# Low parts of the queries accumulated in PSUM, and reciprocals spread by transfers, in an attention and mixture-of-experts block

## The chip, the cores and the metric

The kernel runs on one core of one Trainium2 chip. The metric is the device time of one execution in microseconds; a lower time is better. Times of runs are medians of several executions; the trace is that of one profiled execution.

## The reference, cut to what matters

Input x has 32 sequences of 256 tokens with 128 features. First attention, then a feed-forward block with eight experts, each behind a layer norm and added to x:

```python
q = einsum('bld,dhk->blhk', x, Wq)                  # 16 heads of 64
latent = einsum('bld,dc->blc', x, Wkv_down)         # 32 latent columns
k, v = latent @ Wk_up, latent @ Wv_up
attn = softmax(mask(q k^T / 8))                     # causal
x = x + (attn v) Wout
out = (y * norm_g[:, None, None]).sum(axis=1)       # all 8 experts, gelu, one factor per token
```

## The kernel before, in words

One batch element (256 tokens) is one step of a loop; there are 32. Wq and Wk_up are multiplied at the start into a matrix A, so that a query has 32 columns for each head and the latents serve as keys. The 16 heads lie in four groups (NG = 4, written t) of four heads; a tile q of 128 x 4 x 256 holds all queries of a batch.

Products that need more precision are made from high and low parts in fp32r. `q_hi` is the rounded copy of the queries in PSUM and `q_lo` the rest, q - q_hi. The transfers of `stack_q` (L252 to L258, issued on SyncE, SP) put high, low and high parts below one another in `Qstack`, twelve transfers of 128 KB for a batch; the latents are stacked likewise in `Lstack`. There are three buffers for each.

A step i works on two or three batches at once. On TensorE it makes, group by group, the scores of batch i+1 by query (`scores`, L877 and L880, for the row maxima), the transposed scores of batch i (`scores_T`, L890 and L892, for the exponentials), and in t = 0 and 1 the transposed input, the latents and the queries of batch i+2 (L837, L843, L850, L859). In t = 2 it weighs the latents by the exponentials (`weigh`, L906) for groups 0 and 1; in t = 3 it projects batch i-1 (L930), transposes the maxima of batch i+1 (`transpose_max`, L937) and weighs group 2. At the end it sums the exponentials (`sums`, L917 and L922) and weighs group 3. The matrix `one_t` used there puts the sum of a head and group in a set of 8 rows of the head's 32, by group.

VectorE inverts the sums of batch i-1 (`invert_sums`, L581), takes the maxima of the scores in four groups (L564), spreads the reciprocals with four shuffles (`spread_sums`, L589) after group 0, takes the low part of the latents (`low_latents`, L540), then of the queries (`low_queries`, L546) after the maxima of group 2, and then does the residual (L595), the two parts of the maxima (L573, L575) and the normalization of batch i+3 (L533).

ScalarE copies the transposed input and the latents, takes the exponentials (L445), copies the queries twice (`high_queries`, L421: two halves to q_hi, two halves to q) between the exponentials of t = 1 and t = 2, and copies the weighed latents (L435). GpSimd masks (L320), adds blocks of exponentials (L329) and divides (L337), by multiplying the weighed latents with the spread reciprocals `rdb`.

Each engine runs its instructions in the order in which they are written; semaphores, on which one engine waits for another's count, order the engines. There is no planner. The score banks `scores_q` (PSUM) are reused from group to group, so that TensorE's scores of group t+1 wait for the maxima of group t, bank by bank. The batches 3 to 26 run in a loop on each engine, three to a turn; the others are unrolled. After the last batch the feed-forward part begins, in 16 chunks of 512 tokens (L965, L972 on TensorE; L502, L504 on ScalarE; L665 on VectorE).

## Time and profile before

| | |
|---|---|
| time, median of 3 runs | 1073.17 us (1071.52 to 1073.99) |
| span of the profiled execution | 1072.4 us |
| TensorE matmul busy | 969.7 us (90%) |
| VectorE busy | 866.7 us (81%) |
| ScalarE busy | 673.0 us (63%) |
| GpSimd busy | 550.2 us (51%) |
| SyncE's hardware queue, share of 16 DMA engines | 24.7% |

The profiled execution's own time is known as its span, 1072.4 us, 0.8 us under the median of the runs. Batches take the span's first part until about 685 us, the feed-forward part the rest. PE is TensorE, DVE VectorE, ACT ScalarE, POOL GpSimd; PEld is TensorE's load of weights, SPq the queue of SyncE. Matmuls overlap in the array, so a matmul's duration is longer than the time to the next one's start.

### The profile page before, as it was taken

To read this page: it belongs to the slowest core of one execution; us is meant where nothing else is said; L and a number is where in the kernel's file an instruction comes from. 1 tells how busy PE (TensorE), PEld (TensorE's weight loads), DVE (VectorE), ACT (ScalarE), POOL (GpSimd) and SP (SyncE) were. 2 spreads that over 40 slices of the span, in tenths; PEclk is the share of its full clock that TensorE was granted. 3 is DMA by queue.
4 is the path that set the end of the run, shared out by engine and by line. 5 is a ranking of instruction groups with operands and counts; after the bars stand their busy time and mean duration, and the time that the engine had idled before them with its cause. 6 is when DMAs were issued, how large, how long until landed. Compare 5 with 4: busy or idle time off the path is not lost. (4 is left out here: it accounts for less than half of the span.)

```text
span 1072.4 us, 25493 instructions
## 1 busy us (share of the span) xinstructions
PE 969.7 (90%) x7822; PEld 778.6 (73%) x7822; DVE 866.7 (81%) x3530; ACT 673.0 (63%) x1053; POOL 550.2 (51%) x484
## 2 busy tenths in 40 slices
PE   5589898988898888989889888899999999999998
PEld 4467677777676776777777765588888888888886
DVE  4789998889898998988889977777777777777775
ACT  3046464465464554645546545588888888888886
POOL 2148766667476675765666755733334433333340
PEclk9989998999999999999999998999999999999999
DMA  9523423425234243342342520000000000000000
GB/s 275 129 62 83 101 62 86 96 61 118 63 85 96 61 109 72 77 103 62 81 100 63 118 63 3 1 11 11 11 10 10 10 10 10 20 10 10 10 11 20
DMA packets 36755, 64.08 MB, mean 60 GB/s; under 512 B 7780, under 2 KB 22148, under 8 KB 36676
## 3 DMA queue, kind: packets, MB, share of 16 engines
q1 hardware_dynamic: 33460, 62.17, 24.7%
q10 hardware_dynamic: 3216, 1.07, 0.4%
q8 instruction: 23, 0.38, 0.2%
q14 instruction: 56, 0.46, 0.1%
HBM read 7.64 MB, written 4.19 MB: 11 GB/s over the span
## 5 line engine op out<-in xcount | busy, mean ns | idle before, releaser
L564 DVE CUSTOM_DVE_ANT_0 scores_q<-scores_q,mask 128x128 f32<-128x128 f32 x1008 | 323.3, 392 | 3.6 <-PE scores_q L877 2.6
L665 DVE TENSOR_TENSOR Qstack<-probs,Qstack 128x512 fp32r<-128x512 f32 x256 | 178.9, 700 | 88.9 <-ACT probs L504 87.5
L445 ACT ACTIVATE probs<-scores_k 128x1536 f32<-128x1536 f32 x126 | 183.2, 1454 | 71.5 <-PE scores_k L892 70.6
L972 PE MATMUL bank<-Qstack 128*128 128x512 f32 x768 | 217.5, 391 | 3.2 <-DVE Qstack L665 2.9
L320 POOL TENSOR_SCALAR_AFFINE_SELECT probs<-probs 128x512 f32<-128x512 f32 x256 | 176.3, 713 | 60.1 <-ACT probs L445 59.5
L972 PEld LDWEIGHTS bank<-Qstack 128*128 128x128 f32 x768 | 142.7, 188 | 37.6 <-issue 4.9
L502 ACT ACTIVATE Qstack<-scores_q,b_col 128x512 fp32r<-128x512 f32 x192 | 132.5, 690 | 39.9 <-PE scores_q L965 25.1
L435 ACT ACTIVATE O<-bank 128x256 f32<-128x256 f32 x128 | 45.9, 383 | 172.1 <-PE bank L906 168.8
L564 DVE DVE_READ_ACCUMULATOR2_ANT qmax<- 128x1 f32 x1024 | 141.9, 139 | 0.7
L329 POOL TENSOR_TENSOR probs<-probs 128x512 f32<-128x512 f32 x96 | 132.3, 1392 | 2.7
L504 ACT ACTIVATE probs<-scores_q,b_col 128x512 f32<-128x512 f32 x192 | 130.8, 681 | 0.0
L965 PE MATMUL scores_q<-q_hi,Qstack 128*128 128x512 f32 x384 | 122.9, 401 | 0.0
L307 POOL TENSOR_TENSOR xT_lo<-xnT,xT_hi 128x256 fp32r<-128x256 f32 x32 | 23.4, 730 | 184.3 <-ACT xnT L405 184.3
L880 PE MATMUL scores_q<-Lstack,Qstack 96*128 96x256 f32 x504 | 108.7, 309 | 2.6 <-DVE qmax L564 0.2
L906 PE MATMUL bank<-probs,latent 128*32 128x256 f32 (+1 forms) x2048 | 106.4, 338 | 1.2 <-POOL probs L320 1.0
L581 DVE RECIPROCAL rden<-bank 128x256 f32<-128x256 f32 x32 | 56.3, 1758 | 61.2 <-PE bank L922 41.0
L345 POOL TENSOR_TENSOR rms<-ms,neg_half 128x4 f32<-128x4 f32 x16 | 16.6, 1038 | 168.0 <-DVE ms L637 168.0
L347 POOL TENSOR_TENSOR ez<-euler,z 128x32 f32<-128x32 f32 x16 | 93.1, 5820 | 17.1 <-DVE z L647 17.1
L877 PEld LDWEIGHTS scores_q<-Lstack,Qstack 96*128 96x128 f32 x504 | 68.5, 196 | 41.3 <-issue 27.0
L877 PE MATMUL scores_q<-Lstack,Qstack 96*128 96x128 f32 x504 | 83.5, 289 | 15.5 <-DVE qmax L564 9.9
L880 PEld LDWEIGHTS scores_q<-Lstack,Qstack 96*128 96x128 f32 x504 | 82.0, 198 | 12.3 <-DVE qmax L564 6.4
L890 PE MATMUL scores_k<-Qstack,Lstack 98*128 98x512 f32 x252 | 86.1, 424 | 0.4 <-DMA Qstack<-m_lo 0.3
(161 smaller groups left out, 1812.3 us busy)
## 6 DMA issues: line engine op xcount, KB each, us to landing
Qstack<-q_hi SPq DMA_DIRECT2D x256, 128.0 KB, 2.4
Qstack<-q_lo SPq DMA_DIRECT2D x128, 128.0 KB, 2.3
out<-probs SPq DMA_DIRECT2D x16, 256.0 KB, 2.3
w_raw<-in_L_ffn_w SPq DMA_DIRECT2D x1, 1024.0 KB, 10.7
X<-in_L_attn_x_bld SPq DMA_DIRECT2D x1, 768.0 KB, 6.9
probs<-in_L_attn_Wq SPq DMA_DIRECT2D x1, 512.0 KB, 4.6
probs<-in_L_attn_Wout SPq DMA_DIRECT2D x1, 512.0 KB, 8.3
Qstack<-m_hi ACTq DMA_DIRECT2D x32, 16.0 KB, 2.1
```

The lines of the kernel that those rows point to most:

```text
L320: ins = pool.affine_select(out=part, in_=part, compare_op=ALU.is_ge, fill=0.0, base=0, pattern=[[0, G], [1, P]], channel_multiplier=-1)
L329: pool.tensor_tensor(blocks[:, 3 * G:4 * G, :], blocks[:, 1:2 * G:2, :], blocks[:, 2 * G:3 * G, :], ALU.add).then_inc(summed, 1)
L445: act.activation(Pr[(NG * u + t) % PR][:, 0:PG], bank[:, :, :].rearrange("p a q -> p (a q)"), ACT.Exp).then_inc(exp_done, 1)
L502: act.activation(h_hi[k % NH][:, :], up_banks[k % RU], ACT.Gelu, bias=b1_col[:, k:k + 1]).then_inc(hhi_done, 1)
L504: act.activation(hid[k % NH][:, :], up_banks[k % RU], ACT.Gelu, bias=b1_col[:, k:k + 1]).then_inc(hid_done, 1)
L564: ins = dve.tensor_tensor_reduce(part, part, late, 1.0, MASKED, ALU.add, ALU.max, qmax[:, G * t + j, min(a_, 1):min(a_, 1) + 1])
L665: dve.tensor_tensor(h_lo[k % NH], hid[k % NH], h_hi[k % NH].bitcast(F32), ALU.subtract).then_inc(hlo_done, 1)
L877: ins = pe.matmul(bank[:, 0, j * P:j * P + P], Qs[u][0:KS, h, 0:P], Ls[u][0:KS, 0:P], start=True, stop=True)
L880: ins = pe.matmul(bank[:, a_, j % 2 * L:j % 2 * L + L], Qs[u][0:KS, h, P:L], Ls[u][0:KS, :], start=True, stop=True)
L906: ins = pe.matmul(bank[C * j:C * j + C, q], Ln[u][:, s, :], p, start=(s == 0), stop=(s == 1), skip_group_check=True)
L965: ins = pe.matmul(up_banks[k % RU], ws[:, k // 2, unit], xs[u], start=(m == 0), stop=(m == 2))
L972: ins = pe.matmul(sum_banks[u][:, :], ws[:, k, :], hs[k % NH], start=(k == 0 and m == 0), stop=(k == HC - 1 and m == 2))
```

## The change

Two parts. First, the low part of the queries: the fp32 copy `q` is gone. After the high parts are copied, two matmuls with the negative identity (`queries_rest`) subtract q_hi from the queries that still lie in PSUM, and ScalarE copies the difference to q_lo. Second, the shuffles are gone: four transfers from SyncE copy the rows of the reciprocals to the four group slots, each row to four partitions; the matrix `one_t` lays the sums out so that row 4w + t holds group t.

```diff
+        neg_ident = sb("neg_ident", [P, P], F32R)
-        q = sb("q", [P, NG, L], F32)
...
+                def spread_sums(b):
+
+                    sp.wait_ge(rden_done, b + 1)
+                    for t in range(NG):
+                        sp.dma_start(rdb[:, t, :], rden[t::NG, :].unsqueeze(1).to_broadcast([P // NG, NG, L])).then_inc(rdb_in, 16)
+
...
                 def step(i, r, u, ahead):
+                    if later(i, 1):
+                        spread_sums(i - 1)
                     if ahead >= 2:
                         stack_q(i + 2, *turn(r, u, 2))
                 batches(sp, step)
+                spread_sums(B - 1)
...
                 def divide(b):
                     pool.wait_ge(o_copied, NG * b + NG)
-                    pool.wait_ge(rdb_done, b + 1)
+                    pool.wait_ge(rdb_in, 16 * NG * (b + 1))
...
-                    for dst, done in ((q_hi, q_hi_done), (q, q_copied)):
+                    for dst, ready, done in ((q_hi, q_ready, q_hi_done), (q_lo, q_rest, q_lo_done)):
                         for k in range(2):
-                            act.wait_ge(q_ready, 2 * b + k + 1)
-                            act.activation(dst[:, 2 * k:2 * k + 2, :].rearrange("p t q -> p (t q)"), banks[1 - k][:, :],
-                                           ACT.Copy).then_inc(done, 1)
+                            act.wait_ge(ready, 2 * b + k + 1)
+                            act.activation(columns(dst, k), banks[1 - k][:, :], ACT.Copy).then_inc(done, 1)
...
-                def low_queries(b):
-                    for k in range(2):
-                        dve.wait_ge(q_copied, 2 * b + k + 1)
-                        dve.tensor_tensor(q_lo[:, 2 * k:2 * k + 2, :].rearrange("p t q -> p (t q)"),
...
                 def invert_sums(b):
                     dve.wait_ge(d_ready, b + 1)
                     if later(b, 1):
-                        dve.wait_ge(rdb_done, b)
+                        dve.wait_ge(rdb_in, 16 * NG * b)
                     dve.reciprocal(rden[:, :], banks[0][:, 0:L]).then_inc(rden_done, 1)
-
-                def spread_sums(b):
-                    dve.wait_ge(rden_done, b + 1)
-                    if later(b, 1):
-                        dve.wait_ge(on_done, b)
-                    dve.sem_inc(shuffles_begun, 1)
-                    for t in range(NG):
-                        ins = dve.stream_shuffle(rdb[:, t, :], rden[:, :], [C // NG * t] * 32)
-                    ins.then_inc(rdb_done, 1)
...
+                def queries_rest(b, k):
+
+                    pe.wait_ge(q_hi_done, 2 * b + k + 1)
+                    pe.matmul(banks[1 - k][:, :], neg_ident[:, :], columns(q_hi, k), start=False, stop=True,
+                              skip_group_check=True).then_inc(q_rest, 1)
...
                 queries(1, 0)
                 pe.wait_ge(lat_lo_done, 2)
                 queries(1, 1)
+                queries_rest(1, 0)
+                queries_rest(1, 1)
                 pe.wait_ge(ones_set, 1)
                 pe.wait_ge(vo_copied, 1)
                 for t in range(NG):
                     pe.wait_ge(q_stacked[0][t], 16 * 3)
                     scores(0, t, 0)
...
                                 scores(i + 1, t, u1, (0, 1))
+                            if t == 2 and ahead >= 2:
+                                queries_rest(i + 2, 0)
+                                queries_rest(i + 2, 1)
...
-                                pe.wait_ge(q_copied, 2 * i + 5)
+                                pe.wait_ge(q_lo_done, 2 * i + 5)
```

At the start of the kernel VectorE also makes the negative identity; the two matmuls follow the queries of batches 0 and 1 there too. In a step they stand on TensorE after the first two score groups of t = 2 and ahead of the transposed scores.

## Rows read from the trace of the kernel before

**Rows 1.** Waits from 80 to 620 us: engine, line, releaser; total, times, longest (us)
```profile
PE scores_q L937 <- DVE qmax L564: 32.6, 28, 1.2
...
DVE rden L581 <- issue: 20.1, 7, 3.1
```

**Rows 2.** Timeline of VectorE, 300 to 322 us: start, us, engine, line, operation, count
```profile
301.75 1.99 DVE L546 TENSOR_TENSOR q_lo<-q,q_hi 128x512 fp32r<-128x512 f32 x2
...
309.42 1.76 DVE L581 RECIPROCAL rden<-bank 128x256 f32<-128x256 f32 x1 [1.39 <-PE bank L922]
...
313.57 0.48 DVE L589 STREAM_SHUFFLE rdb<-rden 128x256 f32<-128x256 f32 x1
...
315.16 0.42 DVE L540 TENSOR_TENSOR Lstack<-bank,Lstack 32x256 fp32r<-32x256 f32 x1
```

**Rows 3.** Timeline of TensorE, 300 to 340 us
```profile
306.33 0.28 PE L937 MATMUL scores_q<-ident,qmax 128*32 128x128 f32 x1 [1.20 <-DVE qmax L564]
...
308.52 0.83 PE L922 MATMUL bank<-probs,one_t 128*32 128x256 f32 x16
...
316.83 0.66 PE L877 MATMUL scores_q<-Lstack,Qstack 96*128 96x128 f32 x4 [0.23 <-DVE qmax L564]
...
317.94 0.63 PE L890 MATMUL scores_k<-Qstack,Lstack 98*128 98x512 f32 x2
318.40 0.39 PE L892 MATMUL scores_k<-Qstack,Lstack 98*128 98x512 f32 x1
...
325.27 0.28 PE L937 MATMUL scores_q<-ident,qmax 128*32 128x128 f32 x1 [1.20 <-DVE qmax L564]
```

**Rows 4.** Timeline of ScalarE, 300 to 322 us
```profile
314.30 0.21 ACT L410 ACTIVATE latent<-bank 128x64 f32<-128x64 f32 x1
...
316.34 1.08 ACT L421 ACTIVATE q_hi<-bank 128x512 fp32r<-128x512 f32 x2
317.29 1.11 ACT L421 ACTIVATE q<-bank 128x512 f32<-128x512 f32 x2
318.83 1.45 ACT L445 ACTIVATE probs<-scores_k 128x1536 f32<-128x1536 f32 x1 [0.44 <-PE scores_k L892]
```

**Rows 5.** SyncE's queue in that stretch, and the page's issues (us to landing)
```profile
303.77 2.42 SPq L258 DMA_DIRECT2D Qstack<-q_lo  x4
...
Qstack<-q_lo SPq DMA_DIRECT2D x128, 128.0 KB, 2.3
```

**Rows 6.** Timeline of GpSimd, 300 to 322 us
```profile
301.52 1.68 POOL L320 TENSOR_SCALAR_AFFINE_SELECT probs<-probs 128x512 f32<-128x512 f32 x2
303.17 2.92 POOL L329 TENSOR_TENSOR probs<-probs 128x512 f32<-128x512 f32 x2
306.05 1.22 POOL L320 TENSOR_SCALAR_AFFINE_SELECT probs<-probs 128x512 f32<-128x512 f32 x2
...
317.83 2.38 POOL L337 TENSOR_TENSOR On<-O,rdb 128x1024 f32<-128x1024 f32 x1
```

**Rows 7.** A loop boundary on TensorE; busy, granted clock and DMA behind it
```profile
174.69 0.43 PE L837 MATMUL bank<-ident,xn 128*128 128x128 f32 x2 [1.80 <-DVE rden L581]
...
175.00:194.00 19.00, 18.26 (x180) 15.26 (x178) 15.66 (x78) 10.00 (x16) 12.63 (x13) 0.82 0.37 85
```

**Rows 8.** Timeline of TensorE: transposed maxima in batches 0 and 29
```profile
70.71 0.37 PE L937 MATMUL scores_q<-ident,qmax 128*32 128x128 f32 x1 [2.63 <-DVE qmax L564]
...
636.44 0.39 PE L937 MATMUL scores_q<-ident,qmax 128*32 128x128 f32 x1 [3.58 <-DVE qmax L564]
```

**Rows 9.** Timeline of ScalarE, high queries of batch 1
```profile
37.07 1.08 ACT L421 ACTIVATE q_hi<-bank 128x512 fp32r<-128x512 f32 x2 [9.02 <-DMA Qstack<-q_lo]
```

**Rows 10.** Timelines of VectorE, GpSimd and TensorE at the end of attention
```profile
681.95 1.76 DVE L581 RECIPROCAL rden<-bank 128x256 f32<-128x256 f32 x1 [4.79 <-PE bank L922]
...
685.54 2.67 POOL L337 TENSOR_TENSOR On<-O,rdb 128x1024 f32<-128x1024 f32 x1 [4.57 <-issue]
...
693.39 0.93 PE L972 MATMUL bank<-Qstack 128*128 128x512 f32 x3
```

More of the change, by code:

```diff
@@ L108, in preln_block @@
         consts, zeroed = sem("consts"), sem("zeroed")
-        masks_set, ones_set, selects_begun, shuffles_begun = sem("masks_set"), sem("ones_set"), sem("selects_begun"), sem("shuffles_begun")
+        ones_set, selects_begun = sem("ones_set"), sem("selects_begun")
         k_zeroed, wT_ready, wT_copied, v_copied = sem("k_zeroed"), sem("wT_ready"), sem("wT_copied"), sem("v_copied")
@@ L117, in preln_block @@
         lat_ready, lat_hi_done, lat_lo_done = sem("lat_ready"), sem("lat_hi_done"), sem("lat_lo_done")
-        q_ready, q_hi_done, q_copied, q_lo_done = sem("q_ready"), sem("q_hi_done"), sem("q_copied"), sem("q_lo_done")
+        q_ready, q_hi_done, q_rest, q_lo_done = sem("q_ready"), sem("q_hi_done"), sem("q_rest"), sem("q_lo_done")
+        neg_ready, rdb_in = sem("neg_ready"), sem("rdb_in")
         q_stacked = [[sem(f"q_stacked{i}_{t}") for t in range(NG)] for i in range(NBUF)]
@@ L136, in batches, with columns @@
                 step(i, i // NBUF, i % NBUF, min(3, B - 1 - i))
+        def columns(t, k):
+            return t[:, 2 * k:2 * k + 2, :].rearrange("p a q -> p (a q)")
         def query_banks(b, t):
@@ L157, in preln_block @@
         NH, RU, LAG = 4, 4, 2
-        def columns(t, k):
-            return t[:, 2 * k:2 * k + 2, :].rearrange("p a q -> p (a q)")
         assert (B - 3) % NBUF == 2 and CH == 2 * L and D * 2 == L and E * 2 == H
@@ L280, in _ @@
                 pool.memset(mask[:, :], 0.0).then_inc(zeroed, 1)
-                pool.memset(one_t[:, :, :], 1.0).then_inc(zeroed, 1)
+                pool.memset(one_t[:, :, :], 0.0).then_inc(zeroed, 1)
                 pool.memset(neg_half[:, :], -0.5).then_inc(zeroed, 1)
@@ L297, in _ @@
                                    pattern=[[-1, L]], channel_multiplier=1).then_inc(consts, 1)
-                W = C // NG
-                pool.affine_select(out=one_t[:, :, :], in_=one_t[:, :, :], compare_op=ALU.is_ge, fill=0.0, base=0,
-                                   pattern=[[-W, NG], [1, C]], channel_multiplier=0).then_inc(masks_set, 1)
-                pool.wait_ge(masks_set, 1)
-                pool.affine_select(out=one_t[:, :, :], in_=one_t[:, :, :], compare_op=ALU.is_ge, fill=0.0, base=W - 1,
-                                   pattern=[[W, NG], [-1, C]], channel_multiplier=0).then_inc(consts, 1)
+                pool.affine_select(out=one_t[:, :, :].rearrange("p t (w n) -> p t w n", n=NG),
+                                   in_=one_t[:, :, :].rearrange("p t (w n) -> p t w n", n=NG),
+                                   compare_op=ALU.not_equal, fill=1.0, base=0,
+                                   pattern=[[-1, NG], [0, C // NG], [1, NG]], channel_multiplier=0).then_inc(consts, 1)
                 def low_xT(b):
@@ L706, in _ @@
                 token_stats(0, 0, 0, FIRST)
+                dve.wait_ge(consts, 1)
+                dve.tensor_scalar(neg_ident[:, :], ident[:, :], -1.0, None, ALU.mult).then_inc(neg_ready, 1)
                 dve.wait_ge(rstd_done, 1)
@@ L719, in _ @@
                 token_stats(4, 3, 2 * SQ, SQ // 2)
-                low_queries(1)
                 dve.wait_ge(rstd_done, 2)
@@ L738, in step @@
                             maxima(i + 1, t)
-                        if t == 0 and later(i, 1):
-                            spread_sums(i - 1)
                         if t == 0 and not later(i, 1):
@@ L745, in step @@
                             low_latents(i + 2, (u + 2) % NBUF)
-                        if t == 2 and ahead >= 2:
-                            low_queries(i + 2)
                         if t == 1 and ahead == 1:
@@ L772, in _ @@
                 invert_sums(B - 1)
-                spread_sums(B - 1)
                 def chunk_step(c, r, u, more):
@@ L860, in queries @@
                                             w[:, G * t:G * t + G, :].rearrange("p h c -> p (h c)"), xs[:, :],
-                                            start=(m == 0), stop=(m == 2))
+                                            start=(m == 0 and t % 2 == 0), stop=(m == 2), skip_group_check=True)
                     ins.then_inc(q_ready, 1)
+                def queries_rest(b, k):
+                    pe.wait_ge(q_hi_done, 2 * b + k + 1)
+                    pe.matmul(banks[1 - k][:, :], neg_ident[:, :], columns(q_hi, k), start=False, stop=True,
+                              skip_group_check=True).then_inc(q_rest, 1)
                 def scores(b, t, u, some=(0, 1, 2)):
@@ L1003, in _ @@
                 queries(0, 1)
+                pe.wait_ge(neg_ready, 1)
+                queries_rest(0, 0)
+                queries_rest(0, 1)
                 weights_vo()
-                pe.wait_ge(q_copied, 2)
+                pe.wait_ge(q_lo_done, 2)
                 transpose_x(1)
@@ L1017, in _ @@
                 transpose_max(0)
-                pe.wait_ge(q_copied, 4)
+                pe.wait_ge(q_lo_done, 4)
                 def step(i, r, u, ahead):
@@ L1073, in step @@
                             if ahead >= 2:
-                                pe.wait_ge(q_copied, 2 * i + 6)
+                                pe.wait_ge(q_lo_done, 2 * i + 6)
                             elif ahead:
```

6 lines of the change are left out of this document (1 added, 5 removed).

## The prediction

> **What bounds the kernel now.** I read the share of waits first, then one period of the timeline on each engine. Between 80 and 620 us the kernel repeats one period for each of its batches. TensorE waits in 28 of them, once each and 32.6 us together, for the last row maximum of VectorE before it can transpose the maxima (L937) [rows 1]. That wait is the place to look at: everything behind it on TensorE (weighing, sums of the exponentials) and the reciprocal on VectorE follows from it. Two L937 rows stand 325.27 - 306.33 = 18.94 us apart, which is the ordinary period, and both carry 1.20 us of idle [rows 3].
>
> VectorE's side of one period: `q_lo` 1.99 us (1.91 to the next start), groups of maxima, the residual and the parts of the maxima, 1.39 us of nothing, then the reciprocal at 309.42, which ends at 311.18; four shuffles from 313.57 on, the first 0.48 us long, so that the low latents start at 315.16 [rows 2]. So from reciprocal to last maximum VectorE never rests, 15.7 us; the other 3.2 us of the period are TensorE's transpose, weighing and sums. The loop is bound by VectorE for most of its length, but TensorE has only small waits beside the 1.20: 0.23 at L877 [rows 3], and tails of matmuls that the page counts as busy. TensorE is right behind.
>
> **The change, part by part, in one period.** Times are in the clock of rows 2 to 6; the reciprocal's end, 311.18, is held fixed and everything is placed after it.
>
> 1. *Shuffles leave VectorE.* 315.16 - 313.57 = 1.59 us go. What is late next is the latents: VectorE's low part waits for ScalarE, whose copy of the latents ends at 314.30 + 0.21 = 314.51 [rows 4]. So the low latents start at about 314.6 instead of 315.16: only 0.55 us are won here, and the other 1.0 us becomes VectorE idle.
> 2. *The subtraction of the low queries leaves VectorE.* 1.91 us go, all on VectorE's path, so its maxima could end 0.55 + 1.91 = 2.46 us earlier.
> 3. *Two matmuls of 128x512 are added on TensorE* after the first two score groups of t = 2. The nearest row: two score matmuls with 512 columns take 318.40 - 317.94 = 0.46 us of TensorE's time [rows 3]. They also wait for the high parts on ScalarE, which are ready at 316.34 + 1.08 = 317.42 [rows 4]. TensorE's order: its L877 group moves from 316.83 to 316.35, because the maxima of t = 1 come 0.55 us earlier and its queries hide the rest; the two L880 follow, until 317.2; first matmul to 317.43, second to about 317.73. So 0.54 us, of which some 0.08 is the wait. The transposed scores (L890) then start at 317.73 instead of 317.94: TensorE is 0.21 us ahead, all that is left of its early start. Ends for this cost: nothing, if it falls into TensorE's own waits, and 1.1 us if each of the two also has its tail waited out (0.39 us is the whole length of L892).
> 4. *ScalarE's second pair of copies waits for these matmuls.* Same size as the old pair (1.11 us against 1.08), but it can't start before 317.6 and 318.0 (old: 317.29). It ends at 318.8; the next exponential (now at 318.83) needs it and the transposed scores at 318.6. So it starts when it did: cost nothing, with no reserve. Behind it are masking, the weighing of t = 0 and 1 and the copies of O. If TensorE issues the two matmuls 0.5 us later than I place them, this exponential is 0.5 us late.
> 5. *The wait for the maxima.* With TensorE 0.21 us ahead through t = 2 and 3, the group of t = 3 is ready for VectorE at 320.9 and its maxima end at 323.6; the projection ends at 323.9. So TensorE no longer waits there: 1.20 us less idle. The period ends 0.21 + 1.20 = 1.4 us earlier, minus the residual, which now waits for the projection, not the reverse; it is done 0.6 us after the transpose and TensorE asks for it after 0.9. I take 1.36 us a period, new period 17.6. TensorE becomes the bound; of VectorE's 2.46 us some 1.1 are not used.
> 6. *The spreading by transfers.* SP has issued the last low queries by 303.77 + 2.42 = 306.2 [rows 5] and waits, so the move puts four issues ahead of the next stack on SP's queue: 4 x 0.61 = 2.4 us from 311.2 to 313.7, well before the high queries are ready at 317.42. Landing after 2.3 us [rows 5], so the sums are spread at 316.0. GpSimd divides at 317.83 [rows 6]: 1.8 us of cover, and cost nothing. The old rows are runs of 4 KB to a partition; these are 128 runs of 1 KB, and no row shows them. From below 2.3 us for all four, from above four times 2.3 us in a row behind the issues, 11.6 us.
>
> For the last point, what the skill says stands apart: the Trainium skill, DMA: Bandwidth & Descriptors, section Why small descriptors are slow (HBM only), says transfers within SBUF don't pay for small runs. By that rule the landing is like that of the 4 KB rows and the upper bound is out of reach; no run here shows it yet.
>
> GpSimd: a pair of selects takes 1.68 us while VectorE subtracts the queries, and 1.22 at 306.05 [rows 6]. If the shorter value holds everywhere, its chain behind the exponential (selects, two sums 2.92, selects) ends 0.5 us earlier. The period above needs the last selects some 1.4 us earlier: the early start of their exponential is 0.2, the selects give 0.45, and TensorE has 1.25 us in hand, since it came to the last part of the sums (L922) at 308.52 [rows 3] and the selects ended at 307.27. So GpSimd is not the bound, by half a microsecond; without the shorter selects it would be level.
> The Trainium skill, GPSIMD Engine Reference, section 1, says the SBUF interface is shared and that VectorE instructions with two SBUF inputs contend for it. The trace agrees with 1.68 against 1.22. The rule makes GpSimd faster; without it the gain would be nearer 1.3 us a period than 1.36.
>
> 7. *Loop boundaries.* In 7 periods VectorE needs some 2.9 us before the reciprocal with no releaser ("issue") [rows 1]; TensorE then waits up to 1.80 us at L837 [rows 7]. VectorE's last work before it is the residual chain, which in the new order starts 0.2 to 0.3 us later after the transpose, so 0.3 us of the gain is lost in each: 7 x 0.3. After that longest wait the granted clock was 0.82 over 19 us [rows 7], so part of it ran at 1.2 GHz: TensorE's rate halved. It was the costliest case, the other six had shorter waits. The waits grow by 0.3 us, so I expect more of the seven to be followed by the low clock, about 1.0 us each in an order that TensorE bounds; the ones there are now cost me an estimated 2.7 us together. Change: -7.0 + 2.7 = -4.3 us.
> 8. *First and last batches.* In batch 0 TensorE waits 2.63 us [rows 8]: 1.65 gained from the subtraction. In batch 29 it waits 3.58 [rows 8], so all of 2.46 is gained. Batch 30: 1.3. At the start TensorE's new matmuls of batch 1 stand before the first scores and wait for the high queries, which end at 38.15 [rows 9]; but VectorE had its subtraction of about 2 us in front of its maxima there, until about 40. So bounds are +1 and -3 us and I take +0.9.
> 9. *The end.* The last reciprocal ends at 683.7; GpSimd divides at 685.54 after 4.57 us idle [rows 10]. By transfer: 683.8 + 4 x 0.61 + 2.3 = 688.5 at most, less 0.6 if landing counts from the issue's start: 2.6 us late. The gating and the hidden parts on VectorE wait for it, and TensorE stands at L972, 693.39 [rows 10]; from there on TensorE is the bound and nothing is caught up. With a low clock after the longer wait: -4.6.
>
> **Sum.** 20 ordinary periods x 1.36 = 27.2; 7 boundaries 7.4 - 4.3 = 3.1; batch 29 2.5; batch 30 1.3; start 2.5; end -4.6. Together 32 us. The profiled span was 1072.4 us, so 1040.4; the median of the runs was 1073.17, 0.8 more, so 1041 us.
>
> **Rivals.**
> - *TensorE's order is worse than placed* (point 4): TensorE's two matmuls come late, the exponential with them. Each 0.5 us late takes the 0.2 of lead and 0.3 more; gain 0.8 a period: 28 x 0.8 = 22, less the end and boundaries 6: 1057. For it: no reserve at ScalarE. Against: scores of t = 1 arrive earlier.
> - *The clock stays up.* Idle in each period falls, low-clock stretches vanish everywhere, with VectorE's relief used at once: 28 x 1.4 + 2.7 + 7 - 2.6 = 46, 1027. For it: the 1.20 us wait goes. Against: the waits before the slow stretches are those of the boundary, which grow.
> - *The spreading is late* (slower): the transfers bound GpSimd. The division may start up to 319.9 before the period is as long as now, that is 8.8 us after the reciprocal. At 11.6 us it starts at 322.8, 2.9 us a period: 28 x 2.9 = 81 us slower, less, since the maxima still move: 1130. For it: 128 short runs. Against: rows 5, nearly twice as fast as needed.
> - *Nothing moves:* what VectorE gives up is taken by TensorE exactly (cost 1.1 at point 3 and a late exponential): 1073.
>
> **How the numbers follow.** Forecast 0.52 (1032 to 1050); order worse 0.20 (1050 to 1064); clock up 0.16 (1020 to 1032); nothing moves 0.04; spreading late 0.08. The range 1027 to 1063 leaves out some 0.2. What a measurement tells from no change is 0.2%. Faster 0.89, same 0.03, slower 0.08.
>
> **What would show it.** Right: L937 rows 17.6 us apart with no idle before them; VectorE idle some 1 us before the low latents; `q_lo` on ScalarE before an exponential that starts 7.6 us after the reciprocal's end; the rdb transfers landed 1.5 us or more before the division. Wrong: idle at GpSimd's division (late spreading); longer idle of TensorE before the new matmuls than 0.1 us; the exponential of t = 2 later; granted clock at 1.0 at all boundaries. The prediction fails if the maxima still release L937, or if SP's issue takes more than a microsecond.

## The result, and the profile after

The changed kernel took 1019.77 us (median of 4 runs, 1019.0 to 1023.46) against 1073.58 us of the kernel before on the same chip (1071.52 to 1078.86): a ratio of 0.9499 with a 95% interval of 0.9471 to 0.9527, 5% faster. The forecast was 1041 us with a range of 1027 to 1063. The direction was right and the gain too small: 32 us forecast, 50.7 us measured between the two profiled spans (1072.4 and 1021.7). The changed kernel's profile is of the slowest of its four executions (1023.46 us); some 3.5 us of that are one slow period, which comes up again below.

Where the time came from, by the starts of the transposed maxima (L937 before, L928 after), worked out from the two timelines. Batches are counted by the step in which the transpose runs, as in [rows 8]:

| stretch | before, us | after, us | gain | forecast |
| --- | --- | --- | --- | --- |
| start to batch 1 | 92.27 | 86.73 | 5.5 | 2.5 |
| 20 ordinary periods | 378.8 | 355.0 | 23.7 | 27.2 |
| 7 periods with a loop boundary | 144.1 | 123.9 | 20.2 | 3.1 |
| batch 28 to 29 | 21.31 | 18.08 | 3.2 | 2.5 |
| batch 29 to 30 | 21.57 | 19.95 | 1.6 | 1.3 |
| last transpose to the end | 414.4 | 418.0 | -3.6 | -4.6 |

Where the forecast failed is the third row. First the ordinary period, on TensorE of the changed kernel from 300 to 322 us (start, duration, instruction, count, idle and its releaser):

```profile
301.71 0.28 PE L928 MATMUL scores_q<-ident,qmax 128*32 128x128 f32 x1
...
306.78 0.43 PE L822 MATMUL bank<-ident,xn 128*128 128x128 f32 x2 [0.28 <-DVE rden L580]
...
312.79 0.66 PE L852 MATMUL bank<-q_hi,neg_ident 128*128 128x512 f32 x2
313.28 0.64 PE L881 MATMUL scores_k<-Qstack,Lstack 98*128 98x512 f32 x2
...
319.29 0.28 PE L928 MATMUL scores_q<-ident,qmax 128*32 128x128 f32 x1
```

The 1.20 us in front of the transposed maxima [rows 3] are gone, and the period is 319.29 - 301.71 = 17.58 us where it was 18.94. The new matmuls (L852) run without a wait and take 313.28 - 312.79 = 0.49 us to the next start. VectorE of the same stretch:

```profile
302.02 0.42 DVE L585 TENSOR_TENSOR X<-bank,X 128x256 f32 x1 [0.36 <-PE bank L921]
...
304.89 1.76 DVE L580 RECIPROCAL rden<-bank 128x256 f32<-128x256 f32 x1 [1.28 <-PE bank L913]
...
310.00 0.42 DVE L547 TENSOR_TENSOR Lstack<-bank,Lstack 32x256 fp32r<-32x256 f32 x1 [0.83 <-ACT latent L418]
...
316.60 0.30 DVE L563 CUSTOM_DVE_ANT_0 scores_q<-scores_q,mask 128x128 f32<-128x128 f32 x1 [0.92 <-PE scores_q L868]
```

It has idle time now in four places, three of them behind TensorE: the residual (L585) waits for the projection, the reciprocal for the sums, the maxima of the last group for their scores. The fourth is the low latents, which wait for ScalarE's copy. ScalarE, then SyncE's queue and GpSimd, same stretch:

```profile
311.82 1.08 ACT L429 ACTIVATE q_hi<-bank 128x512 fp32r<-128x512 f32 x2
313.22 1.08 ACT L429 ACTIVATE q_lo<-bank 128x512 fp32r<-128x512 f32 x2 [0.33 <-PE bank L852]
314.19 1.46 ACT L452 ACTIVATE probs<-scores_k 128x1536 f32<-128x1536 f32 x1
```

```profile
306.68 2.52 SPq L266 DMA_DIRECT2D rdb<-rden  x4
...
312.11 1.22 POOL L328 TENSOR_SCALAR_AFFINE_SELECT probs<-probs 128x512 f32<-128x512 f32 x2
313.30 2.39 POOL L345 TENSOR_TENSOR On<-O,rdb 128x1024 f32<-128x1024 f32 x1
315.82 1.22 POOL L328 TENSOR_SCALAR_AFFINE_SELECT probs<-probs 128x512 f32<-128x512 f32 x2
...
rdb<-rden SPq DMA_DIRECT2D x128, 128.0 KB, 2.1
```

The reciprocal ends at 306.65 and the exponential starts at 314.19, 7.54 us later (7.6 forecast). The last transfer is issued by 309.20 and lands in 2.1 us; the division starts at 313.30 with no idle time, 2 us after. All selects take the short 1.22 us a pair; the 1.68 of [rows 6] is gone.

The waits from 80 to 600 us (total, times, longest). Against [rows 1], TensorE waits once for the maxima instead of 28 times, and the "issue" row of the reciprocal is absent, not merely smaller:

```profile
DVE rden L580 <- PE bank L913: 35.4, 27, 2.2
...
PE bank L822 <- DVE rden L580: 7.0, 24, 0.4
...
PE scores_q L928 <- DVE qmax L563: 0.4, 1, 0.4
```

A loop boundary, between the transposes at 266.44 and 284.16, on VectorE:

```profile
269.62 1.76 DVE L580 RECIPROCAL rden<-bank 128x256 f32<-128x256 f32 x1 [1.30 <-PE bank L913]
```

It looks like any other period and takes 17.72 us, with the granted clock at 1.00, where [rows 7] had TensorE waiting 1.80 us and the clock at 0.82. The end of attention, on GpSimd and TensorE:

```profile
633.86 2.38 POOL L345 TENSOR_TENSOR On<-O,rdb 128x1024 f32<-128x1024 f32 x1 [7.21 <-issue]
...
638.87 1.62 PE L963 MATMUL bank<-Qstack 128*128 128x512 f32 x3 [3.27 <-DVE Qstack L655]
```

GpSimd waits 7.21 us for the last spreading (4.57 in [rows 10]; the view names no releaser, but in the code it is the transfers' semaphore), and TensorE 3.27 us for what follows from it. Over all, from the page (busy us, share of the span, instructions): TensorE was the fullest engine before and goes from 90% to 95% of the span, VectorE from 81% to 75%.

```profile
PE 967.5 (95%) x7886; PEld 785.7 (77%) x7886; DVE 765.4 (75%) x3211; ACT 673.3 (66%) x1053; POOL 522.5 (51%) x483
```

### The profile page after: what moved, and what is told of

Read it like the earlier page. It is cut to its first block and busy times, and to the rows that moved or that the text cites. A ratio compares the mean times of both kernels' runs of the same rounds, so it can differ in the third digit from the quotient of the medians.

```text
span 1021.7 us, 25463 instructions
## 1 busy us (share of the span) xinstructions
PE 967.5 (95%) x7886; PEld 785.7 (77%) x7886; DVE 765.4 (75%) x3211; ACT 673.3 (66%) x1053; POOL 522.5 (51%) x483
## 5 line engine op out<-in xcount | busy, mean ns | idle before, releaser
L655 DVE TENSOR_TENSOR Qstack<-probs,Qstack 128x512 fp32r<-128x512 f32 x256 | 176.8, 691 | 91.9 <-ACT probs L511 90.5
L328 POOL TENSOR_SCALAR_AFFINE_SELECT probs<-probs 128x512 f32<-128x512 f32 x256 | 158.3, 642 | 54.7 <-ACT probs L452 52.1
L956 PE MATMUL scores_q<-q_hi,Qstack 128*128 128x512 f32 x384 | 123.9, 404 | 0.0
L337 POOL TENSOR_TENSOR probs<-probs 128x512 f32<-128x512 f32 x96 | 121.5, 1279 | 2.7
L355 POOL TENSOR_TENSOR ez<-euler,z 128x32 f32<-128x32 f32 x16 | 93.1, 5820 | 17.1 <-DVE z L637 17.1
L897 PEld LDWEIGHTS bank<-probs,latent 128*32 128x32 f32 x2048 | 59.2, 112 | 32.1 <-issue 3.2
```

The lines of the kernel that those rows point to most:

```text
L328: ins = pool.affine_select(out=part, in_=part, compare_op=ALU.is_ge, fill=0.0, base=0, pattern=[[0, G], [1, P]], channel_multiplier=-1)
L337: pool.tensor_tensor(blocks[:, 3 * G:4 * G, :], blocks[:, 1:2 * G:2, :], blocks[:, 2 * G:3 * G, :], ALU.add).then_inc(summed, 1)
L355: pool.tensor_tensor(ez[:, :, :].rearrange("p j e -> p (j e)"), euler[:, :], z[:, :, :].rearrange("p j e -> p (j e)"), ALU.pow).then_inc(e ...
L655: dve.tensor_tensor(h_lo[k % NH], hid[k % NH], h_hi[k % NH].bitcast(F32), ALU.subtract).then_inc(hlo_done, 1)
L897: ins = pe.matmul(bank[C * j:C * j + C, q], Ln[u][:, s, :], p, start=(s == 0), stop=(s == 1), skip_group_check=True)
L956: ins = pe.matmul(up_banks[k % RU], ws[:, k // 2, unit], xs[u], start=(m == 0), stop=(m == 2))
```

## What the experiments asked

Two questions. First, why did the "issue" wait vanish at the loop boundaries? One theory (placement): VectorE fetches its instructions by a queue of its own; where the jump back to the head of the loop leaves what it still holds, it stands about 3 us; whether it does so hangs on where in the instruction stream the loop lies, and the change moved it. The rival (relief): the fetch is hidden because VectorE got shorter work or slack. What put placement on the list is a row of the data movement from 200 to 400 us (packets, MB, share of 16 engines): the kernel before has one for VectorE's instruction queue, the changed kernel has none.

```profile
q14 instruction: 17, 0.14, 0.2%
```

Second, what does each half of the change bring, and what bounds the kernel now? Ratios are to the kernel before on the same chip, with 95% intervals.

## Experiments on the place of the loop

The instrument is an increment of a semaphore that nobody waits for. It takes a place in VectorE's stream ahead of the loop and changes nothing in it.

**96 fillers before the loop, in the kernel before.**

```diff
+                for _ in range(96):
+                    dve.sem_inc(filler, 1)
                 for t in range(NG):
                     maxima(0, t)
```

> The kernel before with 96 semaphore increments added on VectorE just before the maxima of batch 0, where it sat idle for 5.2 us. Nothing in the loop is changed; only the place of the loop's code among VectorE's instructions moves by 96. Placement theory: the wait of 2.8 to 3.1 us that VectorE has at each of the 7 loop boundaries in the kernel before is a fetch of instructions (the instruction queue q14 moved 17 packets between 200 and 400 us there, none in the changed kernel), and whether it occurs depends on where the loop's code lies. Then the reciprocals' waits without releaser disappear, q14 is silent in the loop, ordinary periods stay 18.94 us, and the boundary periods fall from 20.15-22.11 to 19.1 us: the run is 9 to 12 us faster than before, 1062 us. Rival theory, relief: the boundary wait vanished in the changed kernel because VectorE now waits for TensorE in each period, so that its sequencer has time to fetch ahead. Then nothing changes here: 1073 us, boundary periods 20.2 us. The Trainium skill, Runtime: NRT & Kernel Launch, section Instruction fetch mechanics, says an engine holds two blocks of 256 instructions and that a branch to a target outside them has to fetch; that speaks for placement.

Measured: 1093.6 us, ratio 1.0176 (1.0149 to 1.0203). Both theories missed the time. The start came 8.2 us later (78.95 against 70.71): the fillers stand on the path, at 0.09 us each. The boundaries did not lose their wait, they got worse: 22.7 us of "issue" in the seven (20.1 before), up to 3.4, periods of 21.1 to 23.1. TensorE waits 2.16 to 2.49 us behind them, and the granted clock over each of the seven periods is 0.85 to 0.92, where the kernel before has 1.00 in four of them. Relief has no reason for that, since the loop is the same; placement has, but this place was no better.

**60 fillers, in the changed kernel.** The same edit with 60.

> The changed kernel with 60 semaphore increments on VectorE just before the maxima of batch 0, where it sat idle for 6.1 us. Placement theory: the loop's code (317 instructions) moves so that it no longer fits where it did; VectorE waits some 2.9 us for instructions at each of the 7 boundaries, q14 moves about 5 packets a boundary, and TensorE waits 1.5 to 2.0 us at L822 there: boundary periods 19.1 us and more instead of 17.7, with a low clock behind some of them, 11 to 18 us slower than the changed kernel: 1031 to 1038 us. Relief theory: 1020 us, boundary periods 17.7 us, since VectorE has the same idle time as in the changed kernel.

Measured: 1042.01 us, ratio 0.9694 (0.9667 to 0.9721), 22 us lost. Its waits from 80 to 600 us, then one boundary on TensorE, then its instruction queue from 200 to 400 us:

```profile
DVE rden L581 <- issue: 20.5, 7, 3.2
PE bank L825 <- DVE rden L581: 16.3, 24, 1.8
```

```profile
328.40 0.28 PE L931 MATMUL scores_q<-ident,qmax 128*32 128x128 f32 x1 [0.22 <-DVE qmax L564]
...
334.71 0.43 PE L825 MATMUL bank<-ident,xn 128*128 128x128 f32 x2 [1.53 <-DVE rden L581]
...
348.62 0.28 PE L931 MATMUL scores_q<-ident,qmax 128*32 128x128 f32 x1
```

```profile
q14 instruction: 19, 0.16, 0.3%
```

The start is where it was (68.99 against 69.22) and the ordinary period is 17.57 us, so the fillers cost nothing themselves (the profile is of the slowest of five executions, 1046.81 us). But the "issue" wait is back, seven times, the instruction queue is back, and a boundary period is 348.62 - 328.40 = 20.22 us; the seven are 19.98 to 21.77. The rival falls: VectorE's work and its slack are those of the changed kernel, and the wait returns with 60 instructions that do nothing. The granted clock from 200 to 400 us is 0.95, against 1.00 in the changed kernel, and over the seven boundary periods it is 0.84 to 0.92, so part of those 3.3 us a boundary (20.99 on average for 17.70) is TensorE at 1.2 GHz after its wait.

**64 fillers in the kernel before,** 32 ahead of the low latents of batch 0 and 32 ahead of its maxima, where fewer should be on the path.

> The kernel before with 64 semaphore increments on VectorE ahead of the loop, 32 where it waits for the first latents (3.9 us idle) and 32 ahead of the maxima of batch 0. The last runs showed that place matters (60 fillers brought the wait back to the changed kernel) but 96 fillers did not take it away here; they made it worse, periods of 21.1 to 23.1 us. Placement in blocks of 128 instructions: the packets of the instruction queue are 8 KB, and about 5 of them pass at each boundary. If the loop's 341 to 353 instructions stay resident only when they touch three such blocks, then the starts of all five placements tried agree on one offset, and a shift by 64 lets this loop fit: no wait without releaser before the reciprocals, q14 silent in the loop, boundary periods 19.1 us, ordinary ones 18.94. Gain 7 x 1.2 and the low clock behind three of them, 9 to 12 us, less up to 4 us that the fillers cost at the start: 1064 to 1069 us. Rival, size: a loop of 341 or more doesn't fit in any place; boundary periods stay at 20.1 to 22.1, and the time at 1073 to 1078.

Measured: 1064.47 us, ratio 0.9914 (0.9894 to 0.9934). The transposes around a boundary, on TensorE:

```profile
225.45 0.28 PE L942 MATMUL scores_q<-ident,qmax 128*32 128x128 f32 x1 [1.20 <-DVE qmax L565]
...
244.46 0.28 PE L942 MATMUL scores_q<-ident,qmax 128*32 128x128 f32 x1 [1.20 <-DVE qmax L565]
...
263.38 0.28 PE L942 MATMUL scores_q<-ident,qmax 128*32 128x128 f32 x1 [1.20 <-DVE qmax L565]
```

The boundary period is 19.01 us, the next one 18.92; there is no "issue" wait and no row of the instruction queue from 200 to 400 us. The 1.20 us of [rows 3] stand. The kernel before, with its loop in a better place, is 0.9% faster and still bound by VectorE. The time is the lower end of what was expected. Placement holds in both directions, and the size of the loop, the rival, falls.

**128 fillers in the changed kernel,** 64 and 64 at the same two points.

> The changed kernel with 128 fillers ahead of the loop on VectorE, 64 where it waits for the first latents and 64 where it waits for the first scores (each takes about 60 ns, so nearly all are hidden). 60 fillers brought the wait at the boundaries back, 1042 us. If the blocks are of 128 instructions, 128 is a whole block and the loop lies in its block as in the changed kernel: boundary periods 17.7 us, q14 silent, 1020 to 1023 us. If the blocks are of 256, it lies half a block off, and, with 317 instructions, may touch three blocks: boundary periods 20 to 22 us, 1042 us. If any shift later than now is bad, 1042 us too.

Measured: 1023.22 us, ratio 0.9523 (0.9491 to 0.9554); boundary periods 17.69 to 17.73 us, no "issue" wait. What 60 fillers spoil, 128 leave whole. It fits a place that counts in steps of 128 instructions (or of a divisor of it).

## Experiments on the parts of the change

**The new matmuls twice,** in the changed kernel. (The second copy subtracts the high parts once more, so the low queries are not the reference's; only the time is meant.)

```diff
-                    pe.matmul(banks[1 - k][:, :], neg_ident[:, :], columns(q_hi, k), start=False, stop=True,
-                              skip_group_check=True).then_inc(q_rest, 1)
+                    for _ in range(2):
+                        ins = pe.matmul(banks[1 - k][:, :], neg_ident[:, :], columns(q_hi, k), start=False, stop=True,
+                                        skip_group_check=True)
+                    ins.then_inc(q_rest, 1)
```

> The changed kernel with each of the two matmuls of the negative identity issued twice (the high part is subtracted twice, so the low part of the queries isn't the reference's). It adds two matmuls of 128x512 to each of 32 batches. If TensorE's order bounds the period, as I worked out, the ordinary period grows from 17.57 by 0.46 to 0.6 us (0.23 us each, and perhaps a later exponential): 30 x 0.5 = 15 us, 1035 us. If the period is set by ScalarE's chain (exponentials and copies), the first extra matmul delays its second pair of copies and the growth is the same or larger (0.6); if VectorE or GpSimd bound it, there would be none and the time stays at 1020 us.

Measured: 1032.72 us, ratio 0.9615 (0.9583 to 0.9647). One period on TensorE:

```profile
305.25 0.29 PE L930 MATMUL scores_q<-ident,qmax 128*32 128x128 f32 x1
...
316.33 1.09 PE L853 MATMUL bank<-q_hi,neg_ident 128*128 128x512 f32 x4
...
323.26 0.28 PE L930 MATMUL scores_q<-ident,qmax 128*32 128x128 f32 x1
```

18.01 us, 0.44 more than 17.57, for 1.09 - 0.66 = 0.43 us more of TensorE's time. All of it comes out at the end. The expectation left open whether ScalarE's chain would show the same growth; it isn't the bound, since from 80 to 600 us TensorE waits 7.7 us in all and none of it for ScalarE, while ScalarE's exponentials wait 50.6 us for TensorE's scores. TensorE is the bound.

**An idle subtraction on VectorE,** ahead of the low latents, in the changed kernel.

```diff
+                            idle_work()   # dve.tensor_tensor(spare, junk_a, junk_b, ALU.subtract), 128x512
```

> The changed kernel with one subtraction of 128x512 from two unused tiles in SBUF to a third on VectorE, in each step before the low latents, where VectorE sat idle 0.83 us waiting for ScalarE. It costs VectorE 0.7 us alone, up to 1.1 beside GpSimd. My theory: of VectorE's relief a part is unused, so the ordinary period stays at 17.6 us and the time at 1020 to 1024 us. Rival: VectorE is still the bound, the period grows by 0.7 us or more and the time to 1040 us. Also: GpSimd's pair of selects of group 0 runs at that time (309.56, 1.22 us); if two-input instructions of VectorE slow GpSimd, it grows toward the 1.68 us that the pair of group 2 took in the kernel before, beside q_lo. If the code of the loop no longer fits (3 instructions more a turn), boundary waits of 2.9 us show that separately.

Measured: 1021.31 us, ratio 0.9505 (0.947 to 0.954). VectorE's timeline:

```profile
308.31 0.68 DVE L556 TENSOR_TENSOR spare<-junk_a,junk_b 128x512 f32<-128x512 f32 x1
...
309.28 0.42 DVE L552 TENSOR_TENSOR Lstack<-bank,Lstack 32x256 fp32r<-32x256 f32 x1 [0.29 <-ACT latent L420]
```

The subtraction fills the idle time (0.83 becomes 0.29) and the ordinary period stays 17.57 us: VectorE has slack. Whether VectorE's subtraction slows GpSimd's selects it doesn't say: the next select starts at 308.84, 0.15 us before the subtraction ends, so the two hardly met. The transfers' half, below, does.

**The queries' half alone,** from the changed kernel: VectorE spreads the sums with four shuffles as before.

```diff
-                    if later(i, 1):
-                        spread_sums(i - 1)          # SyncE, four transfers
+                        if t == 0 and later(i, 1):
+                            spread_by_vector(i - 1) # VectorE, four stream_shuffle
```

> Only the queries' part of the change; the reciprocals are spread by VectorE's four shuffles as before. By my order: the low latents start at 315.16 as before, so TensorE's scores of t = 2 too; the new matmuls add 0.46, and of the 1.9 us that VectorE wins in t = 3 TensorE uses 0.7. Ordinary period 18.2 to 18.3 us, with no wait left for the last maxima. The loop on VectorE has 332 instructions and starts 10 later than in the changed kernel; by blocks of 128 it does not fit, so the wait at the boundaries (2.9 us, periods longer by 1.3 or more) is there. Time 1050 to 1058 us. Rival: the gain is all of this part, period 17.6.

Measured: 1062.49 us, ratio 0.9886 (0.9858 to 0.9915). The ordinary period is 18.07 us, but 18.43 just ahead of a boundary, and the boundaries are 21.75 to 23.28 with the "issue" wait in all seven. The time lies above the 1050 to 1058 us that were expected: the ordinary period was roughly right, and not what a boundary costs in a kernel that TensorE bounds. One, on TensorE:

```profile
221.60 0.28 PE L937 MATMUL scores_q<-ident,qmax 128*32 128x128 f32 x1
...
228.22 0.44 PE L831 MATMUL bank<-ident,xn 128*128 128x128 f32 x2 [1.84 <-DVE rden L577]
...
243.35 0.28 PE L937 MATMUL scores_q<-ident,qmax 128*32 128x128 f32 x1
```

21.75 us, 3.7 over the ordinary period, of which 1.84 - 0.19 = 1.65 is TensorE's longer wait. The granted clock from 200 to 400 us is 0.95; the kernel before had 1.00 there, with shorter waits of the same kind (1.42 to 1.54 us, here 1.84 to 2.07).

**The queries' half with 80 fillers,** 40 and 40.

> Only the queries' part, as before (1062.5 us, ordinary periods 18.07, boundary periods 21.8 to 23.3), with 80 semaphore increments ahead of the loop on VectorE, so that its code begins 80 instructions later. Placement by blocks of 128: the loop now fits in three, q14 is silent, boundary periods are 18.2 us, and the run is 7 x 4 = 28 us faster less 1 to 3 us of fillers: 1035 to 1038 us. Rival: a loop with 332 instructions and 12 shuffles is too large, as the shuffles need more instructions than are written: time 1062 to 1065.

Measured: 1030.52 us, ratio 0.9592 (0.956 to 0.9623), 32 us less than without the fillers. The ordinary period is the same 18.07 us; the boundary periods are 18.13 to 18.16 us and the "issue" wait is gone. So the queries' half misses its expectation without fillers by its place and not by its work; with them it was still 4.5 us faster than the low end of what I had.

**The transfers' half alone,** from the kernel before: four transfers on SyncE, the layout of the sums that they need, no shuffles.

> Only the transfers' part; the low queries are subtracted on VectorE as before. By my order the low latents start 0.55 us earlier and all behind them on VectorE too: the ordinary period falls by 0.55 to 18.4 us and TensorE still waits for the last maxima, 1.2 us in each period. 326 instructions in the loop on VectorE, 9 later than in the changed kernel: on the edge of fitting. Time 1053 to 1062 us, by the boundaries. GpSimd's pair of selects beside the subtraction still takes about 1.7 us. Rival: the shuffles were worth their whole 1.6 us, period 17.4 to 17.6.

Measured: 1040.9 us, ratio 0.9691 (0.9666 to 0.9716). I had given it boundaries with a wait; this loop happens to fit (18.30 to 18.36 us, no "issue" wait). Its ordinary period is 18.17 us, not 18.4. A transpose in it, on TensorE:

```profile
309.82 0.28 PE L932 MATMUL scores_q<-ident,qmax 128*32 128x128 f32 x1 [0.95 <-DVE qmax L571]
```

VectorE is still the bound, as 28 such waits, 27.7 us together, show, and won 0.77 us a period from the shuffles, where I had counted 0.55. The subtraction had become shorter too (932 ns each, 1000 before). This half keeps the subtraction on VectorE and so settles what it does to GpSimd. From GpSimd's and VectorE's timelines:

```profile
303.24 2.39 POOL L344 TENSOR_TENSOR On<-O,rdb 128x1024 f32<-128x1024 f32 x1
305.58 2.13 POOL L327 TENSOR_SCALAR_AFFINE_SELECT probs<-probs 128x512 f32<-128x512 f32 x2
...
310.14 1.22 POOL L327 TENSOR_SCALAR_AFFINE_SELECT probs<-probs 128x512 f32<-128x512 f32 x2
```

```profile
305.49 1.74 DVE L553 TENSOR_TENSOR q_lo<-q,q_hi 128x512 fp32r<-128x512 f32 x2
```

The pair beside the subtraction takes 2.13 us, more than the 1.7 expected, and every other pair about 1.22. In the kernels without the subtraction on VectorE, the queries' half among them, all pairs take the short time. So it is the subtraction that slows the selects, as the prediction had it.

**The last spreading by VectorE,** all others by transfer, twice, and the changed kernel again beside it.

```diff
-                spread_sums(B - 1)        # SyncE
+                spread_by_vector(B - 1)   # VectorE, behind invert_sums(B - 1)
```

> The changed kernel with the reciprocals of the last batch alone spread by VectorE's shuffles. In the prediction the transfers cost 2.6 us there, with nothing to hide them, and a low clock 2 us more; from the last transpose of maxima to the end the changed kernel took 418.0 us and the one before 414.4, so 3.6 us longer. Theory: the division starts 1.8 us after the last reciprocal instead of 4.5, and the run is 2 to 4 us faster than the changed kernel: 1016 to 1018 us. Rival: the end is bound by the feed-forward part's own start, and the time stays at 1020 us.

> The changed kernel with the last batch's reciprocals spread by VectorE, a second time, beside the changed kernel. In its first profile the stretch from the last transpose of maxima to the end was 414.4 us, as in the kernel before, against 418.0 in the changed kernel; its median was 1018.66. If these 3.6 us are there in each run, it is 3 to 4 us faster than the changed kernel now, 1016 to 1017; if the low clock behind the longer wait comes only at times, 1.5 to 2.5 us, 1018.

> The changed kernel unaltered, on the same chip and against the same runs of the kernel before as the next ones: 1019 to 1021 us.

Measured: 1018.66 us, ratio 0.9487 (0.9465 to 0.9509); again 1018.7 us, ratio 0.9472 (0.9445 to 0.95); the changed kernel beside it 1021.91 us, ratio 0.9505 (0.9479 to 0.9531). The last division on GpSimd is back at the 4.57 us of [rows 10]:

```profile
628.77 2.68 POOL L347 TENSOR_TENSOR On<-O,rdb 128x1024 f32<-128x1024 f32 x1 [4.57 <-issue]
```

From the last transpose to the end it takes 414.4 and 415.6 us, against 418.0 and 418.3 in the two profiles of the changed kernel: 2.4 to 3.9 us less in the traces. The other profiles agree: the seven in which VectorE spreads the last batch take 414.0 to 415.6 us from there to the end, the seven in which transfers do it 416.5 to 418.6. The intervals of the whole time overlap, so this is the best version that ran, probably by 1 to 3 us, and not a settled one.

## Why the prediction was wrong in size and right in kind

- **Steps 1 to 5, the period: right.** VectorE is idle 0.83 us ahead of the low latents ("some 1 us"), the new matmuls come without a wait, the exponential starts as placed, and the period is 17.57 us (17.6 forecast). Extra work on TensorE shows in full and extra work on VectorE not at all, as step 5 has it. The halves alone win 0.87 and 0.77 us a period, both together 1.37: they overlap by the 0.27 us by which TensorE catches up. The 20 periods gave 23.7 us and not 27.2 because one, from 139.68 to 160.81, took 21.13 us; TensorE waits 0.71 us in it for a transfer of the maxima's low part (`m_lo`), at 145.89, which lands after 4.4 us where the median is 2.2, and from there to 161 TensorE's granted clock is 0.78. The wait is there more often than not: 0.30 to 0.71 us at that place in seven of the ten profiles of kernels that TensorE bounds. The low clock behind it comes and goes: the same period took 18.22 us when the changed kernel ran again, and 21.07 in one of the two runs with the last spreading on VectorE. So some 3 of those 3.5 us are chance that I had not counted.
- **Step 6, spreading by transfers: right.** A transfer of 128 runs of 1 KB lands in 2.1 us, a little less than the 2.3 of the 4 KB rows; all four are there 2.52 + 2.1 = 4.6 us after the first is issued, well under the 11.6 of the upper bound. The Trainium skill, DMA: Bandwidth & Descriptors, section Why small descriptors are slow (HBM only), says that transfers within SBUF don't pay for small runs: the trace agrees. The shorter selects came as well, everywhere: 1.22 us a pair.
- **Step 7, the loop boundaries: the step that failed.** I had read "issue" as something that stands in front of the reciprocal whatever the kernel, put 0.3 us more on each boundary and a low clock behind it: 3.1 us of gain in all. It measured 20.2 us, because the wait that step 7 kept in all seven boundaries (2.9 us each) is gone with the loop's new place. Periods with a boundary went from 20.58 us on average to 17.70. How much of this is the place hangs on the kernel in which it is counted. In the kernel before, a loop that fits has 19.01: so 7 x (20.58 - 19.01) = 11.0 us are the place, and 7 x (19.01 - 17.70) = 9.2 us the change's own work, the same 1.3 us as in any period. In the changed kernel the place is worth 7 x (20.99 - 17.70) = 23.0 us, and the change with the place kept bad loses 2.8 us (146.9 for the seven periods, 144.1 before).

  That last figure is what step 7 had priced, at a gain of 3.1, so its sum was wrong for a loop in a bad place too. With 60 fillers TensorE waits 1.63 us on average at L825 (up to 1.84). These boundary periods are 3.4 us longer than an ordinary one, of which 1.35 us is the longer wait; the other 2.1 us, at a granted clock of 0.84 to 0.92, stand where I had put 1.0 for the low clock (the profile is of the slowest execution). Had the place stayed bad, the time would have been 1042.0 us by the run with 60 fillers. That it is close to the forecast of 1041 is luck: a larger gain at the start makes up for a part of the boundaries.
- **Step 8: too small.** The start gave 5.5 us and not 2.5. Batch 0's transpose came 1.5 us earlier (70.71 to 69.22), and the period from it to batch 1's took 17.51 us, not 21.56: 4.1 us, where the forecast had 1.0 left for it. TensorE's idle time ahead of batch 0's transpose fell from 2.63 us [rows 8] to 1.75; behind it the granted clock was 0.87 in the kernel before and 1.00 in the changed one. I had worked out the wait and left out the clock that follows it. A part of this is chance as well: behind the same wait of 1.75 us the clock was 0.91 and 0.92 with the idle subtraction and with the queries' half alone, and the period 19.18 and 19.54 us. Batches 29 and 30 gave 3.2 and 1.6 us (2.5 and 1.3).
- **Step 9, the end: right in kind,** -3.6 us for -4.6. GpSimd's wait grew by 2.64 us (2.6 forecast). The low clock that I had added came (0.76 from 636 to 650 us, against 1.00 from 683 to 700 us in the kernel before), but the end lost only 1.0 us beyond the wait where I had put 2.0.
- **The rivals.** "The clock stays up" (0.16, 1027 us) was the nearest and named the wrong cause: clock at 1.00 at the boundaries, as it says, but because VectorE's wait went, not because it mattered less. The prediction had even listed a clock of 1.0 at all boundaries among the signs of being wrong. The late spreading and "nothing moves" are out. With the loop in a fitting place as a rival of its own, at most 7 x 2.9 us less by [rows 1], it would have stood at 1021 and the range would have reached the result.

In sum, 17.1 us of the 18.6 us that the forecast lacked are step 7; the start (+3.0) and the last batches and the end (+2.0) pay for the one slow period (-3.5). What is left up to the 21 us between 1041 and the median of 1019.8 is that the profile is of the slowest execution.

## What to carry to other kernels

A wait with no releaser at a loop's boundary, with packets of that engine's instruction queue in the same stretch, is a fetch of code: it goes and comes with the place of the loop in the stream, so any edit that adds or drops instructions ahead of it can win or lose per cents that have nothing to do with the edit (0.9% in the kernel before as it lay, and 2 to 3% where the low clock follows each of the waits, as in the two kernels that TensorE bounds and in the kernel before with 96 fillers). Before an edit is judged, look for that wait in both traces, and try fillers ahead of the loop. Where an engine is relieved, price it up to the point where the next engine's order binds, as here at 1.37 us out of 2.46.

## What was not expected of the hardware

**Code has a place.** VectorE stands 2.7 to 3.4 us at each of the seven boundaries or not at all; there is nothing between. By place alone:

| kernel | its loop as it lies | with fillers | 
| --- | --- | --- |
| before | 1073 to 1075 us, waits | 64: 1064.5 us, none; 96: 1093.6 us, waits |
| changed | 1019.8 us, none | 60: 1042.0 us, waits; 128: 1023.2 us, none |
| queries' half | 1062.5 us, waits | 80: 1030.5 us, none |

The runs of the queries' half differ by 32 us, three times what the same cure gives the kernel before. The Trainium skill, Runtime: NRT & Kernel Launch, section Instruction fetch mechanics, says that a taken branch whose target lies outside a window of two pages of 256 instructions forces a fetch. The traces agree that the jump back is what fetches: the wait comes after the seven turns that jump back, and not after the eighth, which leaves the loop. They don't agree with the sizes: with a window of two blocks of 256, no position of the stream against the blocks makes the loop fit in the kernel before with 64 and in the changed one with 0 and 128, and not in the kernel before with 0 and 96. The queue moved 0.46 MB in 56 packets in the whole span of the kernel before, 8.2 KB each, and the ten placements that ran are consistent with one rule: the code stays where the loop touches no more than three blocks of 128 instructions (a turn has 317 to 353 of them in the traces). The rule was fitted to the first five placements. It then foretold four right (the kernel before with 64 fillers, the queries' half without and with 80, the changed kernel with 128); the transfers' half, which lay on its edge, was expected to wait and didn't. Four blocks of 96 would fit the ten placements as well, so the size of a block isn't settled by them, and what the engine does inside is open.

**Fillers are not free everywhere.** In a row they take 0.09 to 0.10 us each, not the 60 ns of one expectation above. 96 of them moved the start by 8.2 us, 60 in the same place of the changed kernel by nothing: without the subtraction VectorE is idle there for 6.08 us, and the fillers run from 33.41 to 39.40 us, just inside it. 128 in two places moved the start by 1.9 us.

**What a boundary costs hangs on the clock behind it.** In the kernel before, the waits of TensorE at the boundaries were 1.42 to 1.80 us. Behind the four up to 1.54 us the granted clock stayed at 1.00 and the period was 1.1 to 1.3 us longer than a fitting one; behind the other three it was 0.85 to 0.92, and 1.4 to 3.1 us longer. With 96 fillers the waits were 2.16 to 2.49 us, the clock fell behind all seven, and the periods were 2.1 to 4.1 us longer, although VectorE bounds this kernel too. In the two kernels that TensorE bounds it fell behind all seven as well, behind waits of 1.43 to 2.07 us, and the periods were 2.3 to 5.1 us longer. What calls the clock down stays open here: 1.43 us was enough in one kernel and 1.54 wasn't in another, 0.71 us went ahead of a stretch at 0.78 once, and 1.20 us in every period of the kernel before left it at 1.00 from 200 to 400 us.
